# Attention output by feature from scaled probabilities, in a stream of transformer tiles

**Trace summary.** How to read it: one execution, slowest core, us unless ns; L and a number is a source line. 1 busy time by engine, 2 the same in 40 slices (tenths; PEclk the granted TensorE clock), 3 DMA queues, 4 the chain that set the end, 5 groups by cost and what they waited for, 6 DMA issues and landing times. The chain is left out here.

```text
span 3444.6 us, 176715 instructions
## 1 busy us (share of the span) xinstructions
PE 3236.4 (94%) x74436; PEld 2429.2 (71%) x74436; DVE 2553.1 (74%) x4323; ACT 2661.5 (77%) x4315; POOL 2975.1 (86%) x1748
## 2 busy tenths in 40 slices
PE   4684899999999999999999999999999999999994
PEld 2463577777777777777777777777777777777773
DVE  6555577777777777777777777777777777777766
ACT  4444578888888888888888888888888888888873
POOL 1335789999999999999999999999999999999981
PEclk9556899999999999999999999999999999999996
DMA  0300111111211111211112111112111112111111
GB/s 28 119 7 25 46 30 32 36 31 37 71 37 30 37 30 46 62 37 30 37 30 62 46 36 31 36 32 73 35 34 33 34 34 55 34 33 35 32 32 55
DMA packets 96151, 137.78 MB, mean 40 GB/s; under 512 B 31840, under 2 KB 41312, under 8 KB 94816
## 3 DMA queue, kind: packets, MB, share of 16 engines
q1 hardware_dynamic: 95520, 136.98, 15.5%
q10 hardware_dynamic: 576, 0.05, 0.0%
HBM read 28.66 MB, written 4.19 MB: 10 GB/s over the span
## 5 line engine op out<-in xcount | busy, mean ns | idle before, releaser
L402 PE MATMUL R<-wqkv,xt 128*128 (+1 forms) x2304 | 1064.8, 599 | 13.2 <-POOL xt L720 13.2
L402 PEld LDWEIGHTS R<-wqkv,xt 128*128 128x128 f32 x2304 | 412.7, 192 | 391.3 <-issue 383.2
L742 POOL TENSOR_TENSOR rotated_q<-normed_q,scaled_tables 128x1024 f32<-128x1024 f32 x192 | 453.8, 2363 | 150.1 <-PE R L414 141.3
L744 POOL TENSOR_TENSOR normed_q<-normed_q,scaled_tables 128x1024 f32<-128x1024 f32 x192 | 455.0, 2370 | 15.1
L728 POOL TENSOR_TENSOR normed_k<-normed_k,scaled_tables 128x1024 f32<-128x1024 f32 x192 | 455.4, 2372 | 0.0
L737 POOL TENSOR_TENSOR rotated_k<-rotated_k,normed_k 128x1024 f32<-128x1024 f32 x192 | 454.2, 2366 | 0.1
L726 POOL TENSOR_TENSOR rotated_q<-rotated_q,normed_q 128x1024 f32<-128x1024 f32 x192 | 452.8, 2358 | 0.0
L724 POOL TENSOR_TENSOR rotated_k<-normed_k,scaled_tables 128x1024 f32<-128x1024 f32 x192 | 452.8, 2358 | 0.0
L431 PEld LDWEIGHTS b<-attn_out_t,wo 128*128 128x128 f32 x3072 | 376.2, 193 | 93.2 <-issue 93.2
L584 ACT ACTIVATE probs_t<-R 128x1024 f32<-128x1024 f32 x192 | 196.5, 1024 | 264.7 <-PE R L414 264.7
L431 PE MATMUL b<-attn_out_t,wo 128*128 128x128 f32 x3072 | 377.6, 277 | 2.1 <-issue 2.1
(11 more groups left out here) (272 smaller groups left out, 6773.6 us busy)
## 6 DMA issues: line engine op xcount, KB each, us to landing
values_ring<-values_raw SPq DMA_DIRECT2D x1536, 64.0 KB
wqkv<-in_Wqkv SPq DMA_DIRECT2D x6, 1536.0 KB, 6.8
MS<-in_hidden SPq DMA_DIRECT2D x2, 2048.0 KB, 8.5
wo<-in_Wo SPq DMA_DIRECT2D x6, 512.0 KB, 4.0
keys_t<-in_zeros SPq DMA_DIRECT2D x5, 512.0 KB, 4.2
w<-in_W SPq DMA_DIRECT2D x1, 2304.0 KB, 14.0
tab<-in_rotary SPq DMA_DIRECT2D x1, 2048.0 KB, 16.6
x_mid<-MS SPq DMA_DIRECT2D x8, 256.0 KB, 2.0
```

The costliest lines, as they stand in the source:

```text
L402: mm = pe.matmul(region[:, 512 * h:512 * h + 512], x_tile[:, par, :], wf[:, bass.ds(o, 512)], start=True, stop=True)
L742: pool.tensor_tensor(Q4(rotated_q[:, :]), swapped(normed_q[:, :]), table(par, 1), ALU.mult).then_inc(s["q_sin"], 1)
L744: pool.tensor_tensor(Q4(normed_q[:, :]), Q4(normed_q[:, :]), table(par, 0), ALU.mult).then_inc(s["q_cos"], 1)
```

**Old kernel.**

- time, median of 3 runs: 3440.88 us (3437.19 to 3441.13)
- the profiled execution's own time: 3446.39 us
- its span: 3444.6 us
- mean granted TensorE clock: 0.950 of full speed (1.00 from 1600 to 1984 us)
- busy: TensorE, VectorE, ScalarE, GpSimd: 3236.4, 2553.1, 2661.5, 2975.1 us
- from 1600 to 1984 us, 384 us: TensorE, VectorE, ScalarE, GpSimd: 384.00, 296.93, 319.87, 367.03 us

**Task.**

```python
DIM, DEPTH, HEADS, DIM_HEAD, WINDOW = 128, 6, 16, 64, 32     # INNER = 1024

qkv = x @ Wqkv                                # (b, n, 3 * INNER)
q, k, v = split into 16 heads of 64
q, k = l2norm(q) * qs, l2norm(k) * ksc
q = q * cos * scale + rotate_half(q) * sin * scale
k = k * cos / scale + rotate_half(k) * sin / scale
# windows of 32 queries; keys and values of the own and of the previous window (64)
sim = einsum('bhwie,bhwje->bhwij', bq, bk2) * 8.0     # masked
attn = softmax(sim, -1)
out = einsum('bhwij,bhwje->bhwie', attn, bv2)
x = x + out.reshape(b, n, INNER) @ Wo
xn = layernorm(x) * g + bln                   # feed-forward
a, gate = split(xn @ W1 + b1)
x = x + a * gelu(gate) @ W2 + b2
```

**Change tried.** The probabilities are multiplied by their inverse sums on VectorE, in SBUF, before they are transposed. The attention product then takes the values as weights and the transposed probabilities as moving data, so that the output lies by feature in PSUM and ScalarE copies it straight into the operand of the output projection. The rows of `Wo` are loaded in a matching order of heads, in four parts. `W1` is reloaded in two parts. The order of the passes is new on all engines: keys are projected first, into R0, queries later, into R4; the key and query transposes follow each other; the feed-forward steps move. GpSimd does the same eight operations in another order.

```diff
@@ wo_parts, new @@
+def wo_parts(e, wo, l):
+    blocks = wo[:, :].rearrange("p (a j n) -> p a j n", a=2, n=e["DIM"])
+    heads = e["Wo"][l].rearrange("(j q d) n -> q d j n", q=4, d=e["DH"])
+    return [(a, h, blocks[64 * h:64 * h + 64, a, :, :], heads[2 - a if h else 3 * a]) for a in range(2) for h in range(2)]
@@ TensorE: the attention product @@
-                    for p in range(PAIRS):
-                        for a in range(2):
-                            q = slice(64 * a, 64 * a + 64)
-                            o = a * (INNER // 2) + p * DH
-                            for b in range(B):
-                                t = slice(b * WIN, (b + 1) * WIN)
-                                mm = pe.matmul(R0[t, o:o + DH], probs_t[q, p, t], values_ring[q, b, p * DH:(p + 1) * DH],
-                                               start=True, stop=True)
-                    mm.then_inc(s["attn_made"], 1)
+                    for j in range(PAIRS // 2):
+                        for b in range(B):
+                            t = slice(b * WIN, (b + 1) * WIN)
+                            o = j * P + b * WIN
+                            for p in (2 * j, 2 * j + 1):
+                                for a in range(2):
+                                    q, h = slice(64 * a, 64 * a + 64), (a + p) % 2
+                                    mm = pe.matmul(R2[64 * h:64 * h + 64, 512 * a + o:512 * a + o + WIN],
+                                                   values_ring[q, b, p * DH:(p + 1) * DH], probs_t[q, p, t], start=True, stop=True)
+                    mm.then_inc(s["attn_made"], 1)
@@ TensorE: the output's transposes @@
-                    wait(pe, "attn_normed", n - 3, l)
-                    transposes(R2, attn_out, "attn_transposed")
@@ TensorE: key and query transposes, now next to each other in pass n for tile n-1 @@
+                if here(n - 1, l):
+                    free(l, ("attn_in_sbuf", n - 3), ("values_in_sbuf", n - 1))
+                    wait(pe, "k_rotated", n - 1, l)
+                    transposes(R2, rotated_k, "k_transposed")
+                    free(l, ("k_normed", n), ("q_in_sbuf", n - 2))
+                    wait(pe, "q_rotated", n - 1, l)
+                    transposes(R0, rotated_q, "q_transposed")
@@ ScalarE: the output's copy @@
-                    act.activation(halves(attn_out_t[:, :, :]), banks(R2[:, :]), ACT.Copy).then_inc(s["attn_in_sbuf"], 1)
+                    act.activation(attn_out_t[:, :, :].rearrange("p c t -> p (c t)"), R2[:, :], ACT.Copy).then_inc(s["attn_in_sbuf"], 1)
@@ VectorE: the scaling @@
-                    wait(dve, "attn_made", n - 2, l)
-                    wait(dve, "sums_inverted", n - 2, l)
-                    wait(dve, "attn_transposed", n - 3, l)
-                    dve.tensor_tensor(attn_out[:, :].rearrange("p (c a d) -> p c a d", a=2, d=DH),
-                                      R0[:, :].rearrange("p (a c d) -> p c a d", a=2, d=DH),
-                                      inv_prob_sum[:, :].rearrange("p (c a) -> p c a", a=2).unsqueeze(3).to_broadcast([P, PAIRS, 2, DH]),
-                                      ALU.mult).then_inc(s["attn_normed"], 1)
+                    wait(dve, "sums_inverted", n - 2, l)
+                    pr = probs[:, :, :, :].rearrange("p c a k -> p (c a) k")
+                    dve.tensor_tensor(pr, pr, inv_prob_sum[:, :].unsqueeze(2).to_broadcast([P, HEADS, K2]), ALU.mult).then_inc(s["probs_normed"], 1)
@@ GpSimd: the order, t = n-1 @@
                 if here(t, l):
-                    wait(pool, "k_transposed", t - 1, l)
-                    wait(pool, "k_normed", t, l)
-                    pool.tensor_tensor(Q4(rotated_k[:, :]), swapped(normed_k[:, :]), table(tp, 3), ALU.mult).then_inc(s["k_sin"], 1)
-                    wait(pool, "q_cos", t, l)
-                    pool.tensor_tensor(rotated_q[:, :], rotated_q[:, :], normed_q[:, :], ALU.add).then_inc(s["q_rotated"], 1)
                     wait(pool, "k_sin", t, l)
                     pool.tensor_tensor(Q4(normed_k[:, :]), Q4(normed_k[:, :]), table(tp, 2), ALU.mult).then_inc(s["k_cos"], 1)
+                    wait(pool, "q_transposed", t - 1, l)
+                    wait(pool, "q_normed", t, l)
+                    pool.tensor_tensor(Q4(rotated_q[:, :]), swapped(normed_q[:, :]), table(tp, 1), ALU.mult).then_inc(s["q_sin"], 1)
+                    wait(pool, "q_sin", t, l)
+                    pool.tensor_tensor(Q4(normed_q[:, :]), Q4(normed_q[:, :]), table(tp, 0), ALU.mult).then_inc(s["q_cos"], 1)
+                    wait(pool, "k_cos", t, l)
+                    pool.tensor_tensor(rotated_k[:, :], rotated_k[:, :], normed_k[:, :], ALU.add).then_inc(s["k_rotated"], 1)
...
                 if here(t, l):
-                    wait(pool, "k_cos", t, l)
-                    pool.tensor_tensor(rotated_k[:, :], rotated_k[:, :], normed_k[:, :], ALU.add).then_inc(s["k_rotated"], 1)
+                    wait(pool, "q_cos", t, l)
+                    pool.tensor_tensor(rotated_q[:, :], rotated_q[:, :], normed_q[:, :], ALU.add).then_inc(s["q_rotated"], 1)
                 if here(n, l):
                     wait(pool, "tables_scaled", n, l)
-                    wait(pool, "q_transposed", n - 1, l)
-                    wait(pool, "q_normed", n, l)
-                    pool.tensor_tensor(Q4(rotated_q[:, :]), swapped(normed_q[:, :]), table(par, 1), ALU.mult).then_inc(s["q_sin"], 1)
-                    wait(pool, "q_sin", n, l)
-                    pool.tensor_tensor(Q4(normed_q[:, :]), Q4(normed_q[:, :]), table(par, 0), ALU.mult).then_inc(s["q_cos"], 1)
+                    wait(pool, "k_transposed", n - 1, l)
+                    wait(pool, "k_normed", n, l)
+                    pool.tensor_tensor(Q4(rotated_k[:, :]), swapped(normed_k[:, :]), table(par, 3), ALU.mult).then_inc(s["k_sin"], 1)
```

More of the change, by code:

```diff
@@ L129, in load_weights @@
     sp.dma_start(wqkv[:, 0, :], e["Wqkv"][0]).then_inc(e["wqkv_in"], 16)
-    sp.dma_start(wo[:, :].rearrange("p (c n) -> p c n", n=DIM),
-                 e["Wo"][0].rearrange("(c p) n -> p c n", p=P)).then_inc(e["wo_in"], 16)
+    for a, h, rows, heads in wo_parts(e, wo, 0):
+        sp.dma_start(rows, heads).then_inc(e["wo_in"], 16)
 def layer_norm(nc, e, X, resid, tag):
@@ L331, in stream @@
         values_ring = sb("values_ring", [P, B, PAIRS * DH])
-        attn_out = sb("attn_out", [P, INNER])
         attn_out_t = sb("attn_out_t", [P, PAIRS, P])
@@ L341, in stream @@
         norm_shift = sb("norm_shift", [P, 1])
-        names = ("buffers_cleared keys_cleared mask_in mask_issued w1_in x_copied x_ready queries_made keys_made values_made "
+        names = ("buffers_cleared keys_cleared mask_in mask_issued gate_w_in hidden_w_in x_copied x_ready queries_made keys_made values_made "
                  "q_squared k_squared q_summed k_summed q_sums_clamped k_sums_clamped q_logged k_logged "
@@ L347, in stream @@
                  "maxima_subtracted exps_made exp_sums sums_inverted probs_transposed probs_in_sbuf "
-                 "values_in_sbuf values_by_key transposes_issued attn_issued attn_made attn_normed attn_transposed attn_in_sbuf attn_projected "
+                 "probs_normed values_in_sbuf values_by_key transposes_issued attn_issued attn_made attn_in_sbuf attn_projected "
                  "mid_added mid_centred mid_squared variance_made variance_logged rstd_ready mid_normed "
@@ L425, in body @@
             def body(n, par, l=None):
[L426 to L429, removed]
-                    for p in range(PAIRS):
-                        mm = pe.matmul(b6[:, 384:512], wo[:, p * DIM:(p + 1) * DIM], attn_out_t[:, p, :],
-                                       start=(p == 0), stop=(p == PAIRS - 1))
-                    mm.then_inc(s["attn_projected"], 1)
+                if here(n, l):
+                    pe.wait_ge(wqkv_in, loaded(n))
+                    free(l, ("q_in_sbuf", n - 2), ("k_normed", n - 1))
+                    wait(pe, "x_copied", n, l)
+                    project(n, par, 1, R0, "keys_made")
                 if here(n - 3, l):
@@ L438, in body @@
                     pe.wait_ge(s["mask_in"], layer(n - 2) * 32 + (window(n - 2) + (NW - 1)) // NW * 16 + 16)
+                if here(n - 5, l):
+                    pe.wait_ge(s["gate_w_in"], loaded(n - 5))
+                    wait(pe, "mid_normed", n - 5, l)
+                    for c in range(HC):
+                        mm = pe.matmul(b7[:, c * P:(c + 1) * P], w1_now[:, (HC + c) * P:(HC + c + 1) * P], normed_mid[:, :],
+                                       start=True, stop=True)
+                    mm.then_inc(s["gate_made"], 1)
@@ L439, in body @@
                 if here(n - 3, l):
-                    free(l, ("values_in_sbuf", n - 1), ("variance_logged", n - 5), ("attn_in_sbuf", n - 4))
-                    wait(pe, "exps_made", n - 3, l)
+                    free(l, ("values_in_sbuf", n - 1), ("k_in_sbuf", n - 2), ("attn_in_sbuf", n - 4))
```

(194 more changed lines are left out.)

34 lines of the change are left out of this document (removed).

**Estimate beforehand.** TensorE was taken to bound the kernel at 15.61 us a tile; minus 0.65 us and plus about 0.75 us made 15.7 us, 0.1 us times 192 tiles, about 20 us slower: 3460 us, range 3350 to 3570.

**Effect.** The edit cost 5.6% of the run time.

| | before | after |
|---|---|---|
| time, median of 4 runs | 3441.01 us | 3632.01 us (3630.35 to 3633.86) |
| ratio, 95% interval | | 1.0557 (1.0539 to 1.0575) |
| the profiled execution's own time, and its span | 3446.39, 3444.6 us | 3631.2, 3629.4 us |
| from 1600 to 1984 us: TensorE, VectorE, ScalarE, GpSimd busy | 384.00, 296.93, 319.87, 367.03 us | 357.61, 303.94, 303.57, 353.86 us |

What follows compares the result with a forecast made beforehand.

Steps and rivals of the forecast that it cites:

- TensorE sets the period, with GpSimd at 15.0 us just behind: Steady stream: TensorE, never idle, sets 15.61 us a tile; GpSimd's own work fills about 15.0 us of it.
- The product by feature takes about 2.15 us for 1.42: Attention product on TensorE: between 1.42 us if pair issue limits and 2.8 us if a position's turn does; estimated 2.15 us.
- the 0.65 us of the output's transposes go: TensorE: the 16 transposes of the attention output leave it, saving 0.65 us a tile.
- 15.7 us of TensorE work per tile: TensorE per tile after the change: 0.65 us lost and about 0.75 us gained, giving 15.7 us.
- the 0.1 us of TensorE: Net TensorE growth per tile, times 192 tiles: about 20 us slower; slower had a chance of 0.55.
- The collision costs GpSimd half a microsecond per tile: VectorE's scaling multiply, both full operands in SBUF, beside GpSimd: half a microsecond per tile, floor 15.5 us, just under TensorE's.
- The strongest way to the other side: Product stays at 11 ns a pair, GpSimd loses nothing: period about 15.2 us, 3360 us; chance for faster 0.37.
- the tightly ordered queues have no slack: Engine queues: with GpSimd's floor of 15.5 us just under TensorE's, the tight order was said to have no slack.

**Why the prediction named the direction and missed the size.**

The main cause of the slowdown is that the multiply that scales the probabilities has two full-size reads in SBUF (the probabilities and the spread inverse sums), and that this multiply and GpSimd's rotation operations did not run side by side. With the result written elsewhere but both operands in SBUF the kernel took 3636.8 us; with the 128x16 factor read from PSUM instead, at the same place and size, 3462.4 us. That is 174 us, where the change had cost 191. In the changed kernel itself, VectorE's other multiplies of this size, which normalize keys and queries out of PSUM, took 1.21 to 1.23 us in all 192 tiles. GpSimd's operation grew from 2.36 to 3.36 us where the multiply was ahead by 0.12 us, and the multiply from 1.25 to 3.10 us where GpSimd was ahead by 0.35 us. The Trainium skill says under "SBUF — State Buffer", section "Who interferes with whom", that a VectorE instruction with two SBUF inputs contends with a GpSimd instruction that reads SBUF, and that issue order decides who blocks. The trace agrees for these operations, with the two growths just named. It does not for one other pair, ahead of the stream: a GpSimd operation of 2.20 us on one tensor and a VectorE operation of 0.69 us with two SBUF operands ran at the same time, and neither grew.

- **TensorE sets the period, with GpSimd at 15.0 us just behind.** Right for the kernel before. After the change TensorE has 26 us of pause in 384, and VectorE and GpSimd together set the period.
- **The product by feature takes about 2.15 us for 1.42, and the 0.65 us of the output's transposes go.** Near: it took 2.00 us. With the old form put back on top of the PSUM factor the time fell by 67 us, to 3395.2 us. The sum drawn from it, 15.7 us of TensorE work per tile, was too high: with the PSUM factor, and TensorE's code as the change has it, an unbroken tile took 15.24 us. Beside the lower product, the score matmuls, with no change in their own code, fell from 335.6 to 285.3 us over the run, 0.26 us a tile. So the 0.1 us of TensorE on which the forecast of a slower kernel rested did not exist: with 15.24 us in it, the forecast's own sum would have stopped at GpSimd's 15.5 us, below the 15.61 of the kernel before. That the direction came out right was luck.
- **The collision costs GpSimd half a microsecond per tile, a floor of 15.5 us, hidden under TensorE.** This is the step that failed. The half microsecond was read from another pair, a GpSimd operation on one tensor beside a VectorE operation half as long. Here GpSimd lost 1.00 us where the multiply came first. And where GpSimd came first, the forecast counted nothing for what stands behind the multiply in VectorE's queue: the multiply waited for GpSimd's end, the query normalization waited for the multiply, and GpSimd for the normalization, 2.36 us. The two cases alternated, to 16.66 us a tile for 15.61. With the multiply moved behind the normalization, GpSimd's wait shrank to 0.18 us and its operation took 3.22 us on average: 3529.0 us, so the place ahead of the normalization was worth 103 us of the loss.
- **The strongest way to the other side: neither cost comes, period 15.2 us, 3360 us.** With both costs taken away the kernel took 3395.2 us (its output then lies by token, and the transposes that this needs are left out). GpSimd alternated between 15.01 and 15.72 us a tile, as it waited 0.71 us for the normalized queries in every second tile. The remark that the tightly ordered queues have no slack was right, but nothing was charged for it. What in the new order would have to move to free those 0.71 us was not tried.

**What to carry to other kernels.**

When a scaling moves from the way out of PSUM into SBUF, look at which engine it now meets: beside a GpSimd that was 95% busy, a multiply of 1.25 us with two SBUF operands cost GpSimd 1.00 us where it came first, and itself 1.9 us where it came second. Price such a collision in both orders, and in the second follow the queue: what stands behind the blocked operation, and who waits for that. If the order has to stay, one small operand read from PSUM was enough here to end the collision; what it costs to bring the real inverse sums there was not tried.

**What was not expected of the hardware.**

- The product has the same number of multiplications in both forms, but 128 weight loads of 64x64 with 32 moving columns took 2.00 us, and 128 of 64x32 with 64 moving columns 1.42 us (1.45 us in the new order). A load's own record is longer too, 135 ns on average against 105 ns.
- The 128 score matmuls took 1.73 us a tile before and 1.48 us after, with the same operands and shapes. From their start to that of the next group it was 1.66 us and 1.42 us. The group behind them changed, from transposes to the attention product; with the product in its old form behind them it was 1.28 us (1716.11 to 1717.39 in that run). So the distance depends on the group behind; why was not tried.
- Beside the rotation, in the three cases read, whichever operation came second lost what was left of the first one's time, less 0.13 us. With the multiply 0.12 us ahead, 1.13 us of it were left and GpSimd lost 1.00; 0.23 us ahead, 0.99 were left and GpSimd lost 0.86; with GpSimd 0.35 us ahead, 2.01 us were left and the multiply lost 1.88 (3.10 against 1.22).
- Two SBUF operands alone do not make a collision of that size. Before the stream, beside a GpSimd operation that scales one tensor by a column, a VectorE operation half as long lost at most 0.66 us (1.35 against 0.69 us), while the 2.20 us operation beside it went on; and one that started 0.85 us behind it lost nothing (0.69 us). What makes the difference was not tried.

The two VectorE operations before the stream, each behind the GpSimd operation that it ran beside:

```profile
286.60 2.21 POOL L1634 TENSOR_SCALAR w<-w,lng 128x768 f32<-128x768 f32 x1
286.69 1.35 DVE L1672 SCALAR_TENSOR_TENSOR big<-o_gated_sum,big 128x512 f32<-128x512 f32 x1
...
303.23 2.20 POOL L1634 TENSOR_SCALAR w<-w,lng 128x768 f32<-128x768 f32 x1
304.08 0.69 DVE L1684 SCALAR_TENSOR_TENSOR big<-o_mid_sum,MS 128x512 f32<-128x512 f32 x1
```
